# Causal masks of layer 0: separate 128-row bf16 matmuls replaced by two 64-row matmuls on each score's own half of the array

**Trace summary.** The page is one execution under the profiler, slowest core; times in us unless marked ns, Lnnn a source line. Parts: engine busy times, 40 slices in busy tenths (PEclk is TensorE's granted clock), DMA queues, the critical chain, the costliest instruction groups (busy, mean ns, idle before and its releaser), DMA issues. The chain is left out here.

```text
span 7535.5 us, 117561 instructions
## 1 busy us (share of the span) xinstructions
PE 6475.0 (86%) x37009; PEld 3508.4 (47%) x37009; DVE 5079.3 (67%) x8724; ACT 3339.2 (44%) x5279; POOL 1124.6 (15%) x876
## 2 busy tenths in 40 slices
PE   7999999999989999989999989999999999999322
PEld 4544454444445444545444544454455544544201
DVE  6666666666666666666666666666666666666778
ACT  3445444444444444444444444444544444444100
POOL 1111111111110111111111111011111111111000
PEclk9999999999999999999999999999999989999755
DMA  4333323233332333323223233333332323233202
GB/s 105 71 66 72 65 61 64 57 63 65 70 72 63 71 66 72 66 65 67 54 62 67 63 72 70 65 71 66 72 66 60 63 53 68 63 72 71 101 34 112
DMA packets 288895, 513.65 MB, mean 68 GB/s; under 512 B 35856, under 2 KB 91664, under 8 KB 287632
## 3 DMA queue, kind: packets, MB, share of 16 engines
q1 hardware_dynamic: 288144, 504.43, 30.6%
HBM read 303.22 MB, written 196.61 MB: 66 GB/s over the span
## 5 line engine op out<-in xcount | busy, mean ns | idle before, releaser
L839 DVE TENSOR_REDUCE neg_max<-ring 128x2 f32<-128x1024 f32 (+3 forms) x2176 | 2170.7, 1020 | 1259.0 <-PE ring L1071 865.1
L666 ACT ACTIVATE probs<-ring 128x1024 f32<-128x1024 f32 (+3 forms) x2176 | 1824.9, 864 | 1406.1 <-PE ring L1098 772.6
L1091 PE MATMUL ring<-q_stack,k_stack 50*128 50x512 f32 (+3 forms) x4352 | 936.4, 456 | 277.4 <-ACT probs L666 95.2
L1020 PE MATMUL o_bank<-probs,values 128*32 128x512 f32 (+3 forms) x8712 | 1050.1, 569 | 31.0 <-ACT probs L666 29.6
L1071 PE MATMUL ring<-k_stack,q_stack 48*128 48x512 f32 (+3 forms) x4352 | 934.0, 449 | 139.7 <-ACT probs L666 55.0
L1043 PE MATMUL ring<-xt,wf 128*128 128x512 f32 x2240 | 1016.5, 599 | 4.1 <-ACT xt L1256 0.7
L1091 PEld LDWEIGHTS ring<-q_stack,k_stack 50*128 50x128 f32 x4352 | 410.0, 197 | 938.4 <-issue 460.1
L618 POOL TENSOR_TENSOR rstd<-var_eps,half_neg 128x4 f32<-128x4 f32 x136 | 138.1, 1016 | 4438.9 <-DVE var_eps L894 4438.9
L1071 PEld LDWEIGHTS ring<-k_stack,q_stack 48*128 48x128 f32 x4352 | 404.6, 191 | 671.5 <-issue 233.4
L698 ACT ACTIVATE ring<-ring 128x512 f32<-128x512 f32 x544 | 316.6, 582 | 887.3 <-PE ring L1043 887.3
L1043 PEld LDWEIGHTS ring<-xt,wf 128*128 128x128 f32 x2240 | 414.5, 190 | 478.1 <-issue 440.9
(11 more groups left out here) (193 smaller groups left out, 9022.0 us busy)
## 6 DMA issues: line engine op xcount, KB each, us to landing
qk_dram<-qk SPq DMA_DIRECT2D x272, 512.0 KB, 3.3
q_stack<-qk_dram SPq DMA_DIRECT2D x816, 128.0 KB, 4.2
k_stack<-qk_dram SPq DMA_DIRECT2D x816, 128.0 KB, 6.9
out<-x_in SPq DMA_DIRECT2D x35, 512.0 KB, 2.9
res_dram<-xr SPq DMA_DIRECT2D x34, 512.0 KB, 11.4
x_in<-in_x SPq DMA_DIRECT2D x34, 512.0 KB, 3.5
xr<-in_x SPq DMA_DIRECT2D x34, 512.0 KB, 4.3
x_in<-res_dram SPq DMA_DIRECT2D x34, 512.0 KB, 3.3
```

Source lines behind the costliest of these rows:

```text
L666: nc.scalar.activation(probs[:, u % 2, 2 * jp:2 * jp + 2, q0:S], pair(use)[:, :, q0:S], ACT.Exp, scale=SCALE).then_inc(freed(use), 1)
L839: nc.vector.tensor_reduce(neg_max[:, hf, g, qt, :, at], pair(use)[:, :, 0:keys], AX.X, ALU.max, negate=True).then_inc(freed(use), 1)
L1020: last = nc.tensor.matmul(o_bank[32 * j:32 * j + 32, q0:S], values[:, layer, kt, h * VW:h * VW + 32], probs[:, u % 2, j, q0:S], start=kt = ...
L1091: last = nc.tensor.matmul(pair(use)[:, side, q0:S], k_stack[r, hf, pr, kt * P:(kt + 1) * P], q_stack[r, hf, pr, q0:S], start=True, stop=la ...
```

**Timings so far.**

| what | value |
|---|---|
| median of three runs | 7516.73 us |
| the profiled execution: its time, its span | 7537.31 us, 7535.5 us |
| TensorE matmuls | 6475.0 us busy, 86% of the span, 37009 instructions |
| VectorE | 5079.3 us, 67% |
| ScalarE | 3339.2 us, 44% |
| row maxima (VectorE, line 839) | 2170.7 us, 2176 instructions |
| exponentials (ScalarE, line 666) | 1824.9 us, 2176 instructions |
| scores s and t (TensorE, lines 1071 and 1091) | 934.0 us and 936.4 us, 4352 instructions each |
| masks of s (TensorE, line 1078) | 304.3 us, 2176 instructions of 224 ns mean |
| granted TensorE clock over the span | 0.903 of full speed |

**Reference program.**

```python
scores = jnp.einsum('bhqd,bhkd->bhqk', q, k) * scale
causal = jnp.triu(jnp.ones((s, s), dtype=bool), k=1)
scores = jnp.where(causal[None, None], -jnp.inf, scores)      # layer 0 only
attn = jax.nn.softmax(scores, axis=-1)
out = jnp.einsum('bhqk,bhkd->bhqd', attn, v)
```

**Change tried.** The items sm and tm are gone. After the two matmuls of a layer-0 score (one for each side), the same item issues four small ones: for each side a product of 64 rows that adds the mask to the upper or lower 64 rows of the diagonal block, 128 and 64 columns wide, on the row half of the array that this side's score used. The identity, now shifted in its columns, and the masks are F32R instead of bf16, and each half of the rows holds a mask of its own; they are made once, ahead of the pipeline, by more GpSimd operations. The order of all items and the banks that they take are another list.

```diff
-t00100
-t00101 bias1 tm00100@2 tm00101@5 s0102 sm0102@0 s0103 sm0103@3 qk00@2 pv0010
-t00110 tm00110@3 s0110 sm0110@0 s0111 sm0111@5 s0112 sm0112@0
-t00111 tm00111@3 s0113 sm0113@5 s0120 sm0120@0 qk01@4
+t00100@2 s0102@0 pv0003 h000
+t00101@5 s0103@3 s0110@0 qk00@2
+t00110@3
+t00111@0 s0111@5 pv0010 s0112@2 s0113@5 s0120@0 qk01@4 pv0011
...
-        identb = sb("identb", [P, P], BF16)
-        mask_q = sb("mask_q", [P, P], BF16)
-        mask_k = sb("mask_k", [P, P], BF16)
+        shifted = sb("shifted", [P, 3 * SIDE], F32R)
+        mask_q = sb("mask_q", [P, P], F32R)
+        mask_k = sb("mask_k", [P, P], F32R)
...
+                for half in range(2):
+                    for n, sign, base in ((0, 1, -half * SIDE), (1, -1, (half - 1) * SIDE)):
+                        m = plain[:, half, n, :]
+                        step(nc.gpsimd.affine_select(out=m, in_=m, compare_op=ALU.is_ge, fill=MASKED, base=base,
+                                                     pattern=[[-sign, P]], channel_multiplier=sign))
+                for half in range(2):
+                    r = slice(half * SIDE, (half + 1) * SIDE)
+                    for part in range(3):
+                        c = half if part == 1 else 1 - half
+                        step(nc.gpsimd.tensor_copy(shifted[r, part * SIDE:(part + 1) * SIDE], ident[r, c * SIDE:(c + 1) * SIDE]))
+                    step(nc.gpsimd.tensor_copy(mask_q[r, :], plain[r, half, 0, :]))
+                    step(nc.gpsimd.tensor_copy(mask_k[r, :], plain[r, half, 1, :]))
...
+        def mask_diagonal(banks, block, mask, parts):
+            for n_part, (top, a, n, at) in enumerate(parts):
+                for side in range(2):
+                    r = slice(side * SIDE, (side + 1) * SIDE)
+                    lhs = shifted[r, SIDE:3 * SIDE] if top else shifted[r, 0:P]
+                    c = block * P + at
+                    last = nc.tensor.matmul(banks[:, side, c:c + n], lhs, mask[r, a:a + n],
+                                            start=False, stop=n_part == 1)
+            return last
+
+        MASK_Q = ((True, 0, P, 0), (False, 0, SIDE, SIDE))
+        MASK_K = ((True, SIDE, SIDE, 0), (False, 0, P, 0))
...
-                        if not causal:
-                            last.then_inc(ring_filled, 1)
-                    elif kind == "sm":
-                        layer, hf, pr, qt = i
-                        for side in range(2):
-                            last = nc.tensor.matmul(pair((layer, "s", hf, pr, qt))[:, side, qt * P:(qt + 1) * P], identb[:, :],
-                                                    mask_q[:, :], start=False, stop=True)
+                        if causal:
+                            last = mask_diagonal(pair(use), qt, mask_q, MASK_Q)
                         last.then_inc(ring_filled, 1)
...
-                        if layer:
-                            last.then_inc(ring_filled, 1)
-                    elif kind == "tm":
-                        layer, hf, g, kt, jp = i
-                        for side in range(2):
-                            last = nc.tensor.matmul(pair((layer, "t", hf, g, kt, jp))[:, side, kt * P:(kt + 1) * P],
-                                                    identb[:, :], mask_k[:, :], start=False, stop=True)
+                        if layer == 0:
+                            last = mask_diagonal(pair(use), kt, mask_k, MASK_K)
                         last.then_inc(ring_filled, 1)
```

More of the change, by code:

```diff
@@ L9 @@
 F32R = mybir.dt.float32r
-BF16 = mybir.dt.bfloat16
 ALU = mybir.AluOpType
@@ L97 @@
[L97 to L130, removed]
-t10130@3
[L132 to L148, removed]
+load01
+t00000@0 stats2 pv1113 h111
@@ new lines @@
+t00001@4 s0033@2 y10@1 n111@0
+t00010@4 pv0000 var2 xh2
+t00011@1 y11@4
+t00020@5
+t00021@0
+t00030@2 pv0001 pv0002 m001@6 o10@2 s0100@4 s0101@0 o11@3 out turn2@64
+t00031@0 bias1
+t00100@2 s0102@0 pv0003 h000
+t00101@5 s0103@3 s0110@0 qk00@2
+t00110@3
+t00111@0 s0111@5 pv0010 s0112@2 s0113@5 s0120@0 qk01@4 pv0011
+t00120@5
+t00121@0 s0121@2 m010@4
+t00130@5 s0122@2 s0123@0
+t00131@4 load10 pv0012 qk10@5 qk11@3 v10@1 res n000@6 s0130@4
+t01000@2 s0131@0 pv0013 s0132@5 h001 s0133@3 v11@2 var3
+t01001@0 n001@4 m011@6
@@ new lines @@
+t01010@2 xh3
+t01011@0 pv0100 s1000@3
+t01020@0 pv0101 s1001@5
+t01021@3
+t01030@1 s1002@3
+t01031@0 s1003@5 pv0102 pv0103 h010
+t01100@1
+t01101@3 turn3@65 x_load xr_load
+t01110@0 stats0 var0 s1010@2 pv0110 s1011@5 n010@0
+t01111@2
+t01120@4
+t01121@0 bias0 xh0 res_load s1012@2 turn0@46 pv0111 pv0112 s1013@2
+t01130@0
+t01131@5 load11 s1020@0 s1021@5 s1022@3 c@2 low_c fills0@06 qc@5 fills1@26 kc@0 m100@4 pv0113 s1023@2 s1030@5 s1031@0 fills2@43 s1032@0 s1033@5 fills3@40 s1100@5 split00 s1101@1 split01 qr@4 fills4@06 s1102@2 fills5@42 s1103@3 s1110@0 s1111@5 qs@2 fills6@30 s1112@1 s1113@4 kr@3 ks@0 turned0 h011 n011@6 s1120@4 s1121@1 turned1 fills7@30 s1122@3
@@ new lines @@
+t10000@5 v00@2 split10
+t10001@0 split11 v01@3 y00@2 y01@4 m101@0 pv1000
+t10010@5 s1123@2 s1130@0 o00@4 o01@3
+t10011@1
+t10020@5
+t10021@3 s1131@0 pv1001 var1
+t10030@5 s1132@0
+t10031@3 pv1002 xh1
+t10100@1 turn1@46 m110@5 pv1003 s1133@4 taps h100
+t10101@2 logits@0 g0@5 router@2 u0@6 hid0 n100@4 g1@0 route
+t10110@1
+t10111@5 pv1010
+t10120@1
+t10121@5 pv1011
+t10130@3
+t10131@1 pv1012 load00
+t11000@3 pv1013
+t11001@2 m111@6 h101 u1@1
+t11010@5
+t11011@2 pv1100 down0@56 hid1 g2@4 pv1101 u2@1 down1@26
@@ L149 @@
+t11020@0 s0000@4 s0001@2 s0002@5
+t11021@0 n101@2
+t11030@3 s0003@0
+t11031@5 pv1102 s0010@0 s0011@2 s0012@5 pv1103
+t11100@3 s0013@1 hid2 g3@6 u3@0 h110 s0020@3
+t11101@1 down2@50 hid3
+t11110@3 s0021@5
+t11111@1 pv1110 s0022@3
+t11120@5 m000@2 s0023@0
+t11121@5 n110@4 down3@26 conv@43 relu0 relu1 relu2 relu3 pv1111 s0030@1 s0031@5
+t11130@3
+t11131@0 simple pv1112 s0032@4
 """
@@ L169, in uses_of @@
     kind, *i = item
-    if kind in ("sm", "tm") or kind in ("s", "t") and i[0]:
-        return [(i[0], kind[0], *i[1:])]
-    if kind in ("m", "n", "y"):
+    if kind in ("s", "t", "m", "n", "y"):
         return [(i[0], kind, *i[1:])]
@@ L302, in build_layers @@
             staging = tmp.enter_context(nc.sbuf_tensor("staging", [P, widest], F32))
+            plain = tmp.enter_context(nc.sbuf_tensor("plain", [P, 2, 2, P], F32))
             block = tmp.enter_context(nc.Block())
@@ L342, in _ @@
                              (half_neg[:, :], -0.5), (xt3[:, :, :], 0.0), (values[:, :, :, :], 0.0), (ones[0], 1.0), (ones[1], 1.0), (ident[:, :], 0.0),
-                             (identb[:, :], 0.0), (mask_q[:, :], 0.0), (mask_k[:, :], 0.0)):
+                             (plain[:, :, :, :], 0.0)):
                     step(nc.gpsimd.memset(m, v))
[L345 to L351, removed]
+                step(nc.gpsimd.affine_select(out=ident[:, :], in_=ident[:, :], compare_op=ALU.not_equal, fill=1.0,
+                                             base=0, pattern=[[-1, P]], channel_multiplier=1))
+                for half in range(2):
[10 more added lines that the diff above has]
+                    step(nc.gpsimd.tensor_copy(mask_k[r, :], plain[r, half, 1, :]))
         x_in = sb("x_in", [P, TT, E])
@@ L657, in _ @@
                     kind, *i = item
-                    if kind == "tm" or kind == "t" and i[0]:
+                    if kind == "t":
                         layer, hf, g, kt, jp = i
@@ L832, in _ @@
                     kind, *i = item
-                    if kind == "sm" or kind == "s" and i[0]:
+                    if kind == "s":
                         layer, hf, pr, qt = i
```

**Estimate beforehand.** TensorE's matmuls were taken to set the pace. Cheaper masks would gain it about 6 us a turn, 200 us over 34 turns; 70% of that, 140 us, gets through, giving 7,375 us, range 7,230 to 7,530.

**After the run.** The kernel now needs 9.2% less time.

The changed kernel takes 6834.54 us (median of three runs, 6811.06 to 6837.86) against 7516.73 us: a ratio of 0.9079, 95% interval 0.9054 to 0.9104. It is faster by 682 us; I had predicted 7,375 and a range of 7,230 to 7,530.

What follows compares the result with a forecast made beforehand.

Steps and rivals of the forecast that it cites:

- the new order may lose part to waits: TensorE waiting for ScalarE and VectorE: part of the 200 us gain may be lost, so 140 us was let through.
- TensorE's idle time of about 20 us a turn: TensorE's waits for ScalarE and VectorE: it already idles about 20 us a turn there.
- the cheaper masks: Layer-0 score masks on TensorE: the new form gains 2 to 10 us a turn, say 6, 200 us over 34 turns.
- The stretch of 221.6 us: Steady stretch, about one of the 34 turns: TensorE's matmuls busy 202 us, VectorE 151, ScalarE 108.
- 8 to 16 us a turn for the new form against 18 for the old: 64 masked scores a turn: old masks add about 0.31 us each, or 0.21; new sets 0.09 to 0.22.
- 70% of the gain: Whole run: 70% of TensorE's 200 us gain reaches the end time, 140 us.
- The change of array form that I priced at 0.10 us: TensorE's score starts: a change to or from the half-array form costs about 0.10 us, 0.34 against 0.24.
- The rival side: Four mask products run serially or wait for their sums: 0.44 against 0.31 us, about 280 us slower, 7,800; slower's chance 0.16.

**Why the prediction was wrong.**

**The main cause is the new list of items, not the masks.** With the new list (another order, and other PSUM banks) and the old masks the kernel took 0.9167 of the time before, 630 of the 682 us. With the new masks in the old list it took 1.0168, that is 117 us more than before. I had read the new list only for what follows each score, and then put the rest of it down as a loss ("the new order may lose part to waits"). That step failed: I took TensorE's idle time of about 20 us a turn as given, though the change was a new order, and here it set most of these waits: with the new list TensorE was idle 7.6 us a turn instead of 18.3. That the kernel became faster, as forecast, is luck in so far as the reason given, the cheaper masks, gave some 60 us of it and in the old list a loss. (The stretch of 221.6 us that the prediction took for a turn is longer than one: a turn took 205.0 us. No term of the sum hangs on it.)

**How the list gives so much.** Per turn of 205 us the new list with the old masks has 10.7 us less idle time on TensorE, and 20.4 us less time at the lower of its two clocks, worth up to 10.2 us; together up to 20.9 us, which covers the 19.0 us that a turn became shorter. The idle time that went: 137 us over the run of one wait for VectorE's gate, and most of the short waits for ScalarE's exponentials (216.6 us over the run before, 55.5 with the new list and the old masks). The clock goes with the waits: in the kernel before, a wait of 3.86 us was followed by products that started 0.43 us apart instead of 0.23, until 4 us later:

```profile
3482.54 0.39 PE L1004 MATMUL ring<-wh,qk 128*128 128x256 f32 x1 [3.86 <-DVE moe L959]
...
3484.03 0.63 PE L1004 MATMUL ring<-xt_lo,wh 128*128 128x512 f32 x1
3484.46 0.63 PE L1004 MATMUL ring<-xt_hi,wl 128*128 128x512 f32 x1
...
3486.53 0.39 PE L1004 MATMUL ring<-xt_lo,wh 128*128 128x512 f32 x1
3486.76 0.40 PE L1004 MATMUL ring<-xt_hi,wl 128*128 128x512 f32 x1
```

Putting single waits back into the new list with the old masks showed it directly. One wait a turn for VectorE, 143 us in all, made the kernel 196 us longer between the profiled spans (238 by the ratios to the kernel before), and two short waits a turn for ScalarE, 51 us of idle time, 151 us longer (180 by the ratios); the time at the lower clock rose by 5.7 and 6.4 us a turn. That brings back 350 to 420 of the 630 us; the other waits were not put back. The clock does not fall behind every wait: of 32 turns with the same first short wait of 1.19 us, 26 then had time at the lower clock and took 191.1 us, 6 had none and took 186.8, where turns without the two waits take 186.0. I knew the waits from the page and the low clock from its 0.93, but priced neither; the waits counted by their length alone would still have been half of the gain. The Trainium skill's page "TensorE: Matmul & The Clock Gate" (section "HAM oscillation — how this bites in real kernels") tells of a kernel that falls back to half clock in each long wait between its bursts of matmuls. The 3.86 us wait agrees with it. The same page of the Trainium skill (section "A second HAM failure mode: psum-queue depth-cycling") tells of another kernel whose TensorE is idle briefly but often, and whose clock goes back and forth between the two levels. The 1.19 us waits come nearer to that, but here the lower clock followed a single one of them in 26 of 32 turns.

**The masks' form: about right in size, lost on the way.** I had 8 to 16 us a turn for the new form against 18 for the old, a gain of about 6, 200 us over the run. With the mask products left out (layer 0 then attends to all tokens; 6693.18 us) the changed kernel had about 10 us less work a turn, so the new form's price was inside the range. With the new list, and with waits and clock taken off, the new masks save up to 6.2 us a turn against the old ones. But 1.5 us came back as waits and up to 3.0 as time at the lower clock, so that about 60 us of the run are left of the 200. I had let 70% of the gain through; it was nearer 30%, and with the old list less than nothing: there TensorE saved up to 2.7 us a turn and lost up to 5.0 to the clock (30.3 to 40.3 us a turn at the lower level). In the new list the loss has a place: the wait for the transfer of the keys grew from 8.5 us over the run (old masks) to 37.0 (new masks, longest 2.2). In 8 of 32 turns time at the lower clock follows in the second half of layer 0, each time behind such a wait of 1.4 us or more, and these turns take 190.9 us on average, the other 24 take 182.3; that is some 70 us over the run. The change of array form that I priced at 0.10 us shows in the starts of the kernel before (0.34 us for the first score of a row, 0.24 for the next). But 98 such changes a turn fewer, 213 to 115, would be 9.8 us at that price; the work shrank by 6.2 at most, and 1.7 were left after waits and clock. That four products now stand for two may be the difference; no run isolates it. The Trainium skill's page "TensorEngine Tiling (Array Packing)" (section "Key Properties") says that a change of tiling mode drains the engine. The longer first start agrees with that, but no run here shows the drain by itself.

**The rival side.** That the four small products would run one after another at 0.11 us each, 0.44 us a score, did not happen: a set takes 0.14 to 0.19 us where a score follows. That a slower kernel was possible with these masks was right, for another reason, the clock: in the old list they cost 117 us, with 10 us more of each turn at the lower level and 0.7 us more idle time.

**Open.** Why nearly the same waits leave the clock low for longer in the old list when the masks are small half-array products (40.3 against 30.3 us a turn) was not isolated; it is a difference of traces only. In the new list (15.9 against 9.9 us) the waits differ too, by that for the keys; 3.9 of the 6.0 us lie behind it, in the second half of layer 0. Some waits for the keys of the same length, up to 1.9 us, were not followed by the lower clock, and why is open as well. Nor was the new list taken apart, into order and banks or into single moves: the one move that was tried, VectorE's routing some items earlier in the old list, left VectorE's sequence as it was and the time too (1.0007).

**What to carry to other kernels.**

When a change brings a new order of work, price the waits of the bounding engine first, and count a wait of TensorE as its length plus the stretch at the lower clock that can follow it: here 1.4 to 1.7 times the length in all for a wait of 4.2 us, and 3 to 3.5 times for two of about 1 us, as a mean over turns in which the clock fell and turns in which it did not. A saving of work on an engine that also waits is worth only what neither the waits nor the clock take back, so change the form of the work with the list fixed, and the list with the form fixed, before saying which one paid. And before moving an item, check that the engine it is meant for has work among the items that it crosses.

**What the runs showed of the hardware that was not expected.**

- A single gap of 1.19 us on TensorE, in a stretch of small products, was followed by time at the lower clock in 26 of 32 turns (6.7 us on average) and by none in 6. Gaps of 1.4 to 2.2 us before the keys of the changed kernel were followed by it in 8 turns, and gaps of up to 1.9 us in other turns were not. The length of a single gap alone does not tell whether the clock falls.
- Narrow products in F32R on half of the rows keep close to the rate of wide ones: behind a 256-wide score the 64-wide pair starts 0.06 us after the 128-wide pair, and 512-wide scores in a row, in the kernel before, start 0.24 us apart, 0.06 for 128 columns. The set of four takes 0.14 us there. But a 128-wide and a 256-wide score, each with its four mask products, both take 0.35 us: the set is 0.05 us longer behind the narrower score.
- The gap at the start of a turn, where the profile shows nothing that TensorE waits for and the program jumps back, costs TensorE 143 us over 33 turns in the changed kernel and 94 in the one before, and each time there is time at the lower clock behind it. In the new list with the old masks the stretch behind it holds 8.0 of the 9.9 us a turn at the lower clock.
